# A decoder layer's FFN in three ranges of 460 columns, with its last low-rank term summed on turned tiles

## The diff under test

- Gate and up go by three ranges of 460 columns. A range holds 115 columns of each of the four quarters (345 with one of padding).
- TensorE turns each quarter of a range with a transpose of its own, four to a PSUM bank. VectorE adds the four turned quarters (`HF`) and rounds the sum; GpSimd makes its low part. ScalarE copies the turned quarters to SBUF (`HT`).
- The product with `a2` is matmuls on the turned quarters, into four groups of 32 partitions; the product with `b2` is three fp32r passes that end each half of the down projection.
- W2 and `b2` are rounded to fp32r, and the down projection is fp32r passes. GpSimd makes the low part of W2 behind `ts_lo`, the low-rank factor of gate and up.
- `a2` is no longer broadcast to all partitions (192 KB for 1376 KB), nor `b2` (256 KB for 512 KB).

```diff
+            def project(j, w):
+                b = (g_b, u_b)[w][j]
                 for i, (rows, wts) in enumerate(((XFH, W13H), (XFH, W13L), (XFL, W13H))):
...
+                    pe.matmul(b[:, 0:FP], rows[:], wts[:, j, w, :], start=i == 0, stop=False)
+            def low_rank(j, w):
+                b, done = ((g_b, gate_ps), (u_b, up_ps))[w]
+                pe.matmul(b[j][:, 0:FP], TS[0:3 * LG, :], BS[0:3 * LG, w, j * FP:(j + 1) * FP], start=False, stop=True).then_inc(done, 1)
+            def turn_hidden(j):
+                pe.wait_ge(h_done, j + 1)
+                for q in range(4):
+                    ins = pe.transpose(ht_b[j][0:FJ, q * P:(q + 1) * P], Hb[:, j, q * FJ:(q + 1) * FJ], EYE[:])
+                ins.then_inc(ht_ps, 1)
+            def low_hidden(j):
+                pe.wait_ge(ht_out, j + 1)
+                for q in range(4):
+                    ins = pe.matmul(t_b[LG * q:LG * (q + 1), 0:ROWS], A2T[0:FJ, j, q, :], HT[j][0:FJ, q * P:(q + 1) * P],
+                                    start=j == 0, stop=j == FC - 1)
...
+            def down(j, halves=(0, 1)):
+                pe.wait_ge(hf_hi, j + 1)
+                for i, (rows, wts) in enumerate(((HFH, W2H), (HFH, W2L), (HFL, W2H))):
+                    if i == 2:
+                        pe.wait_ge(hf_lo, j + 1)
+                    for n in halves:
+                        pe.matmul(down_b[n][:, 0:HALF], rows[0:FJ, j, :], wts[0:FJ, j, n * HALF:(n + 1) * HALF],
+                                  start=j == 0 and i == 0, stop=False)
...
-            gate_up(0)
+            project(0, 0)
+            project(0, 1)
...
-            gate_up(1)
-            gate_up(2, (0,))
+            project(1, 0)
             pe.wait_ge(bs_spread, 6 * 16)
             pe.wait_ge(ts_lo, 1)
+            low_rank(0, 0)
+            low_rank(0, 1)
+            low_rank(1, 0)
+            project(1, 1)
+            low_rank(1, 1)
+            project(2, 0)
+            low_rank(2, 0)
+            turn_hidden(0)
+            project(2, 1)
+            low_rank(2, 1)
+            turn_hidden(1)
             pe.wait_ge(silu_done, 2)
+            pe.wait_ge(w2_hi, 1)
+            pe.wait_ge(w2_lo, 1)
+            pe.wait_ge(loaded["a2"], 16)
+            low_hidden(0)
+            turn_hidden(2)
+            down(0)
+            down(1)
+            low_hidden(1)
+            low_hidden(2)
+            pe.wait_ge(b2_lo, 1)
             for n in range(2):
+                down(2, (n,))
+                pe.wait_ge(tt_lo, 1)
+                c = slice(n * HALF, (n + 1) * HALF)
+                pe.matmul(down_b[n][:, 0:HALF], TT[:, 0, :], B2H[:, c], start=False, stop=False)
+                pe.matmul(down_b[n][:, 0:HALF], TT[:, 0, :], B2L[:, c], start=False, stop=False)
+                pe.matmul(down_b[n][:, 0:HALF], TT[:, 1, :], B2H[:, c], start=False, stop=True).then_inc(down_ps, 1)
 # ScalarE
             act.activation(W13H[:, 1:], W13[:, 1:], ACT.Copy).then_inc(w13_hi, 1)
+            act.wait_ge(loaded["w2"], 16)
+            act.wait_ge(wo_ps, 2 * CH)
+            act.activation(W2H, W2[:], ACT.Copy).then_inc(w2_hi, 1)
+            act.wait_ge(loaded["b2"], 16)
+            act.activation(B2H, B2[:], ACT.Copy).then_inc(b2_hi, 1)
...
+            def turned_out(j):
+                if j < FC - 1:
+                    act.wait_ge(hf_sum, j + 1)
+                else:
+                    act.wait_ge(ht_ps, j + 1)
+                act.activation(HT[j][0:FJ, :], ht_b[j][0:FJ, :], ACT.Copy).then_inc(ht_out, 1)
+            turned_out(0)
             act.wait_ge(rstd_done, 3)
             act.activation(XN2[:], XN2[:], ACT.Identity, scale=r4[:]).then_inc(x2n_done, 1)
...
+            turned_out(1)
+            turned_out(2)
 # GpSimd
             pool.wait_ge(w13_lo, 2)
...
+            pool.wait_ge(wo_ps, 2 * CH)
+            pool.wait_ge(b2_hi, 1)
+            pool.tensor_tensor(B2L, B2[:], B2H.bitcast(F32), ALU.subtract).then_inc(b2_lo, 1)
+            pool.wait_ge(b2_lo, 1)
+            pool.wait_ge(w2_hi, 1)
+            pool.wait_ge(ts_lo, 1)
+            pool.tensor_tensor(W2L, W2[:], W2H.bitcast(F32), ALU.subtract).then_inc(w2_lo, 1)
+            pool.wait_ge(w2_lo, 1)
+            for j in range(FC):
+                pool.wait_ge(hf_hi, j + 1)
+                pool.tensor_tensor(HFL[0:FJ, j], HF[0:FJ, j], HFH[0:FJ, j].bitcast(F32), ALU.subtract).then_inc(hf_lo, 1)
 # VectorE
+            def quarters_summed(j):
+                if j < FC - 1:
+                    dve.wait_ge(ht_ps, j + 1)
+                else:
+                    dve.wait_ge(ht_out, j + 1)
+                turned = ht_b[j] if j < FC - 1 else HT[j]
+                dve.tensor_reduce(HF[0:FJ, j], turned[0:FJ, :].rearrange("f (q r) -> f r q", q=4), AX.X, ALU.add).then_inc(hf_sum, 1)
+                dve.wait_ge(hf_sum, j + 1)
+                dve.tensor_copy(HFH[0:FJ, j], HF[0:FJ, j]).then_inc(hf_hi, 1)
+            hidden(0)
+            hidden(1)
+            quarters_summed(0)
+            hidden(2)
+            quarters_summed(1)
+            quarters_summed(2)
+            dve.wait_ge(t_ps, 1)
+            dve.tensor_scalar(TT[:, 0, :], t_b[:, 0:ROWS], 0.5, None, ALU.mult).then_inc(tt_hi, 1)
+            dve.wait_ge(tt_hi, 1)
+            dve.scalar_tensor_tensor(out=TT[:, 1, :], in0=t_b[:, 0:ROWS], scalar=0.5, in1=TT[:, 0, :].bitcast(F32),
...
+            for n in range(2):
                 dve.wait_ge(down_ps, n + 1)
-                dve.tensor_tensor(ROWSB[:, c], down_b[n][:, 0:HALF], RES[:, 1, c], ALU.add).then_inc(rows_added, 1)
+                dve.tensor_tensor(ROWSB[:, c], down_b[n][:, 0:HALF], XN2[:, c], ALU.add).then_inc(rows_added, 1)
```

More of the change, by code:

```diff
@@ L27 @@
 FQ = F // 4
-FW = [128, 128, 88]
-FC = len(FW)
+FC = 3
+FJ = -(-FQ // FC)
+FP = 4 * FJ
 R = 2
 LG = 32
-BW = 2 * R * F // P
+BW = 2 * R * FC * FP // P + 1
 SCALE = float(np.float32(1.0) / np.sqrt(np.float32(HD)))
@@ L80, in decoder_layer @@
                 first_use.enter_context(nc.sbuf_tensor(name, [P] + shape, dt))
-                for name, shape, dt in (("WQ", [KV, KD, G * HD], F32), ("WO", [KV, CH, D], F32), ("W13", [4, 2, FQ], F32),
+                for name, shape, dt in (("WQ", [KV, KD, G * HD], F32), ("WO", [KV, CH, D], F32), ("W13", [FC, 2, FP], F32),
                                         ("WKV", [2, KD, KV * HD], F32), ("DT", [KD, HALF], F32), ("FOLD", [KD, ROWS], F32),
                                         ("SQ", [4, ROWS], F32), ("WVH", [R * 4 * FQ], F32R)))
-        WOH, WOL, W13L = sb("WOH", [KV, CH, D], F32R), sb("WOL", [KV, CH, D], F32R), sb("W13L", [4, 2, FQ], F32R)
+        WOH, WOL, W13L = sb("WOH", [KV, CH, D], F32R), sb("WOL", [KV, CH, D], F32R), sb("W13L", [FC, 2, FP], F32R)
         WKVR = sb("WKVR", [2 * KD * KV * HD], F32R)
-        W13H = WKVR[:, 0:8 * FQ].rearrange("p (q w f) -> p q w f", q=4, w=2)
+        W13H = WKVR[:, 0:FC * 2 * FP].rearrange("p (j w f) -> p j w f", j=FC, w=2)
+        W2H, W2L, B2H, B2L = WOH[:, 0], WOL[:, 0], WOH[:, 1, 0], WOL[:, 1, 0]
         WVL = WKVR[:, KD * KV * HD:].rearrange("p (k f) -> p k f", k=KD)
         OTL = sb("OTL", [KD * HALF], F32R)[:, 0:2 * CH * ROWS].rearrange("p (a m r) -> p a m r", a=2, m=CH)
-        X1H, X1L, A2 = sb("X1H", [KD, ROWS], F32R), sb("X1L", [KD, ROWS], F32R), sb("A2", [R, 4, FQ])
+        X1H, X1L = sb("X1H", [KD, ROWS], F32R), sb("X1L", [KD, ROWS], F32R)
+        A2T = sb("A2T", [R * 4 * FQ])[:, 0:FC * 4 * LG].rearrange("p (j q m) -> p j q m", j=FC, q=4)
+        HFH, HFL = X1H[:, 0:FC], X1L[:, 0:FC]
         WVH = WVH[:, 0:KD * KV * HD].rearrange("p (k f) -> p k f", k=KD)
@@ L99, in decoder_layer @@
         W2 = sb("W2", [FC, D])
-        A13, B13, B2 = sb("A13", [KD, 3 * LG]), sb("B13", [BW]), sb("B2", [R, D])
+        A13, B13, B2 = sb("A13", [KD, 3 * LG]), sb("B13", [BW]), sb("B2", [D])
         B13H, B13L = sb("B13H", [BW], F32R), sb("B13L", [BW], F32R)
@@ L123, in decoder_layer @@
         XQ, XC = sb("XQ", [2, P]), sb("XC", [P])
[L124 to L131, removed]
+        X2T, XN2, XFH, XFL, TS, BS = sb("X2T", [KD, ROWS]), sb("XN2", [D]), sb("XFH", [ROWS], F32R), sb("XFL", [ROWS], F32R), sb("TS", [ROWS], F32R), sb("BS", [2, S // R * BW], F32R)
+        SG, Hb = sb("SG", [FC, FP]), sb("Hb", [FC, FP])
+        TT = sb("TT", [2, ROWS], F32R)
+        HT, HF = [E1, WM, WF], PP[:, 0]
         bk = [bank(f"bank{i}") for i in range(8)]
@@ L136, in decoder_layer @@
         rstd_b, q_b, s_b, pt_b, pv_b, wo_acc = bk[3], bk[0:2], [bk[2], bk[5]], bk[3], [bk[6], bk[0], bk[6], bk[1]], bk[4]
-        x2_b, xf_b, lora_b, g_b, u_b, hf_b, down_b = (
-            bk[3], bk[6], bk[6], [bk[0], bk[1], bk[2], bk[5]], [bk[7], bk[4], bk[6], bk[3]], [bk[7], bk[0], bk[1]], [bk[4], bk[6]])
+        x2_b, xf_b, lora_b, g_b, u_b, ht_b, t_b, down_b = (
+            bk[3], bk[6], bk[6], [bk[0], bk[1], bk[2]], [bk[7], bk[4], bk[5]], [bk[3], bk[6], bk[0]], bk[7], [bk[1], bk[4]])
         names = ["xT", "xN", "ctx", "fwd0", "fwd1", "inv", "ctab", "eye", "wk", "wv"]
```

(105 more changed lines are left out.)

## What the kernel has to compute

```python
def qlora_linear(x, wq, A, B):
    return x @ tile(wq, (1, 4)).T + x @ A.T @ B.T * 0.5

x = layernorm(x + autocorrelation(x))                  # (16, 64, 512)
x = layernorm(x + cross_attention(x, ctx, Wq, Wk, Wv, Wo))
gate = silu(qlora_linear(x, w1q, a1, b1))              # w1q: (1376, 128), rank 2
up = qlora_linear(x, w3q, a3, b3)
out = layernorm(x + qlora_linear(gate * up, w2q, a2, b2))   # w2q: (512, 344)
```

## Where the time went without the edit

| | |
|---|---|
| time, median of 3 runs | 79.44 us (79.16 to 79.46) |
| profiled execution, its own time | 79.55 us |
| its span, slowest core | 77.7 us (8 cores: 76.6 to 77.8) |
| PE busy | 68.4 us (88%) |
| DVE busy | 42.6 us (55%) |
| ACT busy | 48.3 us (62%) |
| POOL busy | 32.0 us (41%) |
| DMA | 14.46 MB |

### One profiled run, no edit

One profiled execution on the slowest core, in us unless ns is written; L12 is line 12 of the kernel. 1 busy time (PEld: TensorE's weight loads), 2 busy tenths in 40 slices (PEclk: granted clock), 3 DMA queues, 4 the chain that ended last, 5 costly groups with the idle time before them and its releaser, 6 DMA issues.

```text
span 77.7 us, 1496 instructions; the slowest of 8 cores (76.6 to 77.8 us)
## 1 busy us (share of the span) xinstructions
PE 68.4 (88%) x548; PEld 56.1 (72%) x548; DVE 42.6 (55%) x115; ACT 48.3 (62%) x121; POOL 32.0 (41%) x21
## 2 busy tenths in 40 slices
PE   3997994999999999999989999999999999999000
PEld 1355634999669999999969978678864999986000
DVE  1120497376960990246065737684127846899970
ACT  6133752692799619979997799991003687777010
POOL 6700000011009960692963936999950002950000
PEclk9999999999999999999999999999999999999997
DMA  0889989999999999972159988687000000000004
GB/s 0 267 99 230 311 280 319 315 317 344 335 338 332 316 367 324 344 249 59 18 181 312 258 284 268 238 303 281 17 0 0 0 0 0 0 0 0 0 0 135
DMA packets 4146, 14.46 MB, mean 186 GB/s; under 512 B 940, under 2 KB 1836, under 8 KB 3884
## 3 DMA queue, kind: packets, MB, share of 16 engines
q1 hardware_dynamic: 3996, 14.25, 58.5%
q10 hardware_dynamic: 144, 0.13, 0.5%
HBM read 14.05 MB, written 0.26 MB: 184 GB/s over the span
## 4 chain that ended last, share of the span: by engine, by line
PE 58%; DMA 12%; DVE 12%; ACT 8%; issue 3%; SPq 3%; DVEq 0%
PE bank L239 14%; DMA WKV<-in_wkT 12%; PE bank L362 11%; PE bank L454 5%; PE bank L268 4%; PE bank L335 4%; PE bank L246 3%; SPq L175 3%; PE bank L223 2%; PE bank L308 2%; PE bank L357 2%; PE bank L344 2%; ACT bank L607 2%; ACT WOH L589 2%; PE bank L458 2%
## 5 line engine op out<-in xcount | busy, mean ns | idle before, releaser
L690 POOL TENSOR_TENSOR WOL<-WO,WOH 128x1536 fp32r<-128x1536 f32 x4 | 13.8, 3460 | 8.5 <-ACT WOH L589 8.5
L262 PE MATMUL bank<-BUSY 128*128 128x512 bf16 x29 | 8.5, 449 | 1.2 <-DVE BUSY L746 1.2
L239 PE MATMUL bank<-XT,WQ 128*128 128x128 f32 x72 | 8.5, 275 | 0.0
L239 PEld LDWEIGHTS bank<-XT,WQ 128*128 128x128 f32 x72 | 8.3, 192 | 0.0
L512 ACT ACT_TABLE_LOAD x6 | 7.7, 1283 | 0.8 <-PEq L996 0.7
L702 POOL TENSOR_TENSOR PA<-Hb,A 128x344 f32<-128x344 f32 x3 | 3.6, 1228 | 8.2 <-DVE Hb L917 8.2
L262 PEld LDWEIGHTS bank<-BUSY 128*128 128x128 bf16 x29 | 3.0, 110 | 5.1 <-issue 1.9
L694 POOL TENSOR_TENSOR W13L<-W,WKVR 128x688 fp32r<-128x688 f32 (+1 forms) x2 | 6.3, 3163 | 0.1
L589 ACT ACTIVATE WOH<-WO 128x1536 fp32r<-128x1536 f32 x4 | 5.9, 1484 | 0.1
L670 POOL CAST B13H<-B 128x43 fp32r<-128x43 f32 x1 | 0.2, 219 | 13.7 <-DMA B<-in_b 13.7
L607 ACT ACTIVATE bank<-bank,nb 128x128 f32<-128x128 f32 x16 | 5.4, 338 | 0.6 <-DVE nb L823 0.5
(11 more groups left out here) (176 smaller groups left out, 174.3 us busy)
## 6 DMA issues: line engine op xcount, KB each, us to landing
WQ<-in_wqT SPq DMA_DIRECT2D x4, 768.0 KB, 14.6
WO<-in_woT SPq DMA_DIRECT2D x4, 768.0 KB, 21.5
W<-in_w SPq DMA_DIRECT2D x1, 1376.0 KB, 9.1
A<-in_a SPq DMA_DIRECT2D x1, 1376.0 KB, 15.8
WKV<-in_wkT SPq DMA_DIRECT2D x1, 768.0 KB, 9.6
WKV<-in_wvT SPq DMA_DIRECT2D x1, 768.0 KB, 11.3
W<-in_w2T SPq DMA_DIRECT2D x1, 768.0 KB, 11.1
IT<-in_inv SPq DMA_DIRECT2D x1, 512.0 KB, 10.3
```

Of the source, the lines that this page charges most:

```text
L239: ins = pe.matmul(dst[:, m * P:(m + 1) * P], wts[:, k, m * P:(m + 1) * P], act[:, k, :], start=i == 0, stop=i == KD - 1)
L262: pe.matmul(dst[:], BUSY[:, 0:P], BUSY[:], start=True, stop=True)
L690: pool.tensor_tensor(WOL[:, v], WO[:, v], WOH[:, v].bitcast(F32), ALU.subtract).then_inc(wo_lo, 1)
```

## Expected

TensorE's queue behind VectorE's third product (transposes, down ranges, low-rank steps), then roundings and final matmuls, was to bring `down_ps` near 72.35 us for 71.99, its second half 0.1 later still: plus 0.5 us, so 79.95 us, range 79.1 to 81.0.

## Measured

New time over old: 1.0111, so slower.

The changed kernel takes 80.49 us (median of 5 runs) beside 79.46 us for the kernel before in the same session. The ratio is 1.0111, 95% interval 1.0072 to 1.015: 1.1% slower, about 0.9 us. In some runs the cores of one die show a lower granted clock (0.82 to 0.83 on two of them) and the time is about 7 us longer, 87.17 us in one of these five; the medians are over all runs, while ratios, intervals and distances leave such runs and cores out.

A forecast was written before the change was run, and what follows sets the result against it.

The forecast's parts named there:

- The start of the low-rank matmuls of gate and up: TensorE, after gate and up for range 0: these matmuls start about 63.6 us, their earlier slot nearly giving back 0.3 us.
- the end of the third product: VectorE's third product, after two products of about 0.65 us, a reduction of 0.69 and a rounding of 0.29: ends about 68.15.
- the end of the two down ranges: TensorE, behind the third product's transposes (to 68.75 us): two ranges of six 256-column matmuls, 0.72 each, to 70.25.
- A product: VectorE, before its third product: two products of about 0.65 us each, 0.574 scaled to 460 columns.
- TensorE's passes behind 63.6: TensorE from about 63.6 us: 14 passes of 0.21 us and four transposes of 0.44, to 67.0.
- ScalarE's copies of 0.60 and the last reduction run beside this: Behind the third product: ScalarE's copies (0.60 us) and VectorE's last reduction run beside TensorE's queue, adding nothing to the sum.
- the forecast chain: Third product, transposes, two down ranges, two low-rank steps, two roundings, three matmuls and a handoff: `down_ps` near 72.35 us.
- Three matmuls and a handoff, 0.5: End of the chain to `down_ps`, behind two roundings with handoffs (0.7 us): three matmuls and a handoff take 0.5 us.
- The two low-rank steps behind the down ranges: TensorE, behind the down ranges' end at 70.25 us: estimated at half of eight full passes of 0.11, to about 71.1.
- The start of the old addition: Before the change, VectorE closes the ring: the chain reaches the down projection's first addition at 71.99 us.
- The way to the other side: Low-rank steps and down ranges slip under the copies, only the last range's work counts: about 71.8 and 79.2 us.
- If GpSimd slows under VectorE: Risk case for GpSimd's work, whose low part of W2 (3.46 us) just fits: the end moves to 81 us.

## Afterwards

### Why the prediction held, and where its sum fell short

The main cause of the 1.1%: the change puts two chains of nearly equal length behind the last product, and each of them alone ends later than the one chain of VectorE's row-wise sums that it takes away. Distances from the attention's last addition to the second addition of the down projection tell it:

| | us |
|---|---|
| kernel before | 14.83 |
| kernel before, term of `a2` and `b2` left out | 14.11 |
| changed kernel | 15.54 |
| changed, last range summed early from PSUM (only the term's chain is left) | 15.36 |
| changed, term left out (only the last sum's chain is left) | 15.13 |
| changed, both | 13.90 |

The term of `a2` and `b2` (the low-rank term of the down projection) had cost 0.72 us by rows (14.83 less 14.11). On turned tiles it costs 1.46 (15.36 less 13.90), since its two last steps stand in TensorE's queue behind both down ranges, and two roundings and three passes with `b2` follow. The other chain, ScalarE's two copies and the sum of the last range from SBUF, costs 1.23 by itself (15.13 less 13.90). Together they cost 1.64 (15.54 less 13.90) and not the sum of the two, 2.69, as they run side by side. The three ranges as such are no loss: without the term and with an early sum they end 0.21 us before the old quarters (13.90 for 14.11).

Point by point:

- Slower was forecast, by 0.5 us, to 79.95 in a range of 79.1 to 81.0. Measured is 80.49, and 0.9 us by the ratio. Direction and range hold; the sum was too small, and it followed the chain that ends second.
- The start of the low-rank matmuls of gate and up was put at 63.6 us (63.48 measured), the end of the third product at 68.15 (68.11), the low part of W2 at 67.0 (67.04), the end of the two down ranges at 70.25 (70.36). These points came out, and W2 held nothing up: TensorE was still turning range 1 until 67.74 and then waited for ScalarE's first copy. Not every term on the way was right. A product was put at 0.65 us as 0.574 scaled from 344 to 460 columns; that scaling gives 0.77, and 0.70 was measured. The rounding was put at 0.29 and took 0.23. TensorE's passes behind 63.6 were counted as 14 and are 15; VectorE came to the range that this delayed only at 68.02.
- "ScalarE's copies of 0.60 and the last reduction run beside this" is the step that failed: the forecast had TensorE's queue of down ranges and low-rank steps end the kernel, and put the copies and the sum of the last range at nothing. The second copy stood behind the first, from 69.23, and the sum took 1.08 us from SBUF where 0.69 had been put for one from PSUM. It ended at 70.95, and its rounding, GpSimd's low part (0.46) and a down pass held the passes with `b2`. With that sum read from PSUM it took 0.69 us, and the first addition started 0.13 us earlier; with the sum moved ahead of the copy as well, 0.18. This is what the step cost, because the forecast chain stood so close behind.
- "Three matmuls and a handoff, 0.5", for the passes with `b2`, was too short: with the sum read from PSUM, 0.79 us passed from the end of the last rounding (71.40) to the addition (72.19). The pass behind the wait started at 71.45 together with the load of its weights, which are the rounded values themselves, and the next pass started 0.23 us later, for 0.12 between passes in a row; the last took its full 0.28, and 0.11 more went by to the addition. The two low-rank steps behind the down ranges were put too long, at 0.88 us for 0.57 to 0.62. These two misses of 0.3 us cancel, so it is in part luck that the forecast chain, once it ended the kernel, reached the first addition at 14.55 to 14.60 us where the forecast's 72.35 stands for 14.48 (less 57.87).
- The start of the old addition was taken from the chain (71.99); the row itself starts at 71.90.
- The way to the other side, that the low-rank steps slip under the copies, did not come: the steps ran behind the down ranges, from 70.36 to about 71.0, when the copies were done. Even with those steps and the term's passes left out altogether, the late sum held the end at 14.33 us to the first addition, for 14.03 before.
- "If GpSimd slows under VectorE" had the danger on the wrong engine. With GpSimd's wait for the low-rank factor of gate and up taken away, its low part of W2 took 3.51 us for 3.54, and it was VectorE that stopped. The kernel took 85.54 us (ratio to before 1.0769), 5.53 us more in the FFN of the slowest core. Kept, the wait costs nothing that the trace shows.

What the runs don't settle is whether another order of the down ranges and low-rank steps would shorten the term's chain; none was tried.

### What to carry to other kernels

When work leaves an engine that closes the chain, add up every new chain to the same end and not the likeliest alone: here two stood less than 0.2 us apart, so that taking either away gave 0.18 or 0.40 us, and both edits together 1.63. A sum that moves to matmuls is priced with its place in TensorE's queue (here 1.46 us for 0.72 by rows) and the roundings and passes behind it, not by the matmuls. Ahead of a long GpSimd operation on SBUF, look for a VectorE operation with two SBUF inputs on the path that it may meet.

### What the runs showed of the hardware

- With GpSimd's wait taken away, VectorE's addition of two SBUF operands stood still for as long as a GpSimd subtraction ran: 3.72 us for 0.42; it started 0.07 us behind GpSimd's 3.51 us and ended 0.28 us behind them. The Trainium skill says in "SBUF — State Buffer", section "Who interferes with whom", that a VectorE instruction with two SBUF inputs contends with a GpSimd instruction that reads SBUF, that the contention is an exclusive lock, and that the order of issue decides which of the two blocks. This trace agrees. In the changed kernel GpSimd's subtraction for `b2` ended at 58.57 us, 0.15 us before the same addition began.
- The kernel before shows the same on the chain that closed it. Two of VectorE's products of `Hb` with `a2`, of the same shape, took 1.22 and 0.51 us; GpSimd's three products, the last of which took 1.55 us where the shortest took 0.93, ended at 69.21, inside the longer one. So about as much as the row-wise term cost, 0.72 us, may have been this meeting with GpSimd; no run tried the rows without it. The rows (the trace calls the unused outputs `CORR` and `REP`):

```profile
65.56 3.65 POOL L702 TENSOR_TENSOR PA<-Hb,A 128x344 f32<-128x344 f32 x3 [8.17 <-DVE Hb L917]
...
68.36 1.22 DVE L912 SCALAR_TENSOR_TENSOR CORR<-Hb,A 128x344 f32<-128x344 f32 x1
...
69.51 0.51 DVE L912 SCALAR_TENSOR_TENSOR REP<-Hb,A 128x344 f32<-128x344 f32 x1
```

- The block on VectorE cost more than its length. On the slowest core of the kernel without GpSimd's wait TensorE, idle for 3.48 us, was granted 0.50 of its clock in the next 3.5 us, and 2.2 of the 5.53 us are this. On core 0 it was idle for 3.43 us, the granted clock stayed at 1.00, and the loss was 3.27 us.
- VectorE sums four elements that lie 512 bytes apart in 1.08 us from SBUF and 0.69 us from PSUM, for the same 115x512 elements; a maximum over a contiguous 128x512 from PSUM also took 0.69. The Trainium skill, "SBUF — State Buffer", section "Door 1: The DMA port swizzle (why `[64,N]` ≈ `[32,N]`)", says that SBUF has lines of 16 bytes and that an access that crosses to a new line pays a penalty. The 0.39 us point that way. VectorE's search for the largest values in 512 contiguous elements of SBUF took 0.70 us in the kernel before, so the time is not of SBUF alone; that the crossings are its cause is not shown, as no run summed contiguous SBUF.
- Matmuls into four groups of 32 partitions took 0.62 us for 16 passes of 128 columns, 0.039 each, with the last sum early, and 0.57 with it read from PSUM behind the copies; four transposes of 128 columns took 0.44, 0.11 each.
